# A row's tail set between the heads of the next phase: a two-layer cross-attention and mixture-of-experts kernel

## The chip, the cores and the metric

The kernel runs on one core of a Trainium2 chip. The metric is the device time of one execution in microseconds. Three runs of the kernel before gave a median of 2014.92 us (2014.47 to 2019.19).

## What is computed

Eight batch rows b of 512 tokens with 256 channels pass through two layers. Each layer is a cross-attention to 1024 context tokens with 16 heads of 16 channels, then a mixture of experts. With `LN` a layer norm:

```python
x = x + xattn0(LN(x), ctx, mask over keys)            # scores / 4, softmax, values, @ wo.T
x = x + moe0(LN(x))      # 8 experts, top 2, weights normalized; silu(gate)*up, down
x = x + xattn1(LN(x), ctx, mask == 0 -> -1e9)         # with biases
x = x + moe1(LN(x))      # 64 experts, top 8, capacity 128, plus a shared FFN of width 512,
                         # times a sigmoid gate
```

With the given masks every row attends to one chunk of 256 keys in either layer, so each loop over chunks runs once.

## The kernel before

**Phases.** `rows(l)` runs phases r = -3 to 7 for each layer. In phase r four rows are worked on (`rows_of_phase`): row r+1 is row_a, whose score maxima are found; row r is row_b, whose scores are made again, put through exp and weighed with the values; row r+2 is row_k, whose keys and values are made; row r+3 is row_q, whose front (layer norm, queries) is made. Each phase has two parts on every engine. `scores(l, r)` is a loop over chunks with the 16 heads written out; `rest(l, r)` stands behind it.

**The heads loop.** For each head TensorE makes two units of scores for the maximum (L703, in layer 0 a mask product L707 each) and two for exp (L714, L717). VectorE reduces the first kind (L1213), ScalarE does exp on the second kind (L981), TensorE multiplies the probabilities with the values (L730), and VectorE adds these to `ot` (L1203). Keys and values of row_k are made between the heads (L742, L751). The scores for the maximum go round three PSUM banks, the key products have the fourth, the scores for exp have `yy`.

**The rest.** This is a chain for row_b: the maximum is split for row_a (L1227 to L1235), transposed (L808) and kept in `mT` by ScalarE (L998); `ot` is transposed (L802), normalized (L1243), transposed (L815), multiplied with wo (L823) and added to the row (L1252, in layer 1 L1256); then come layer norm statistics, `pow` on GpSimd (L617), the normalized row (L1190), its transposes (L857), router logits (L862), top-k on VectorE (router0 from L1332, router1 from L1377), positions (L872 to L875) and slots (`dispatch`, to L1430). In layer 1 the shared feed-forward stands in it too (L887 gate and up, L1048 silu on ScalarE, L1435, L848 down). The front of row_q stands between (L830, L835, L1009 to L1026, L1262 to L1266). Logits, transposes and shared products use the banks of the scores, so TensorE does the rest between two loops.

**Loads between two loops.** SyncE's queue holds, in order, six loads of 256 KB to `q_stack` (L493), the three rows of `mT` (L497), six of 128 KB to `k_max` and six to `k_exp` (L429), `v_now` (L454), the context chunk (L461), in layer 1 the mask (L466). `k_max` and `k_exp` are single tiles, so each load waits for the last scores of the loop ahead (`wait_apart(sp, z["a_scores"], ...)`, `z["b_scores"]`). Each of these loads writes 16 partitions. In layer 0 ScalarE's queue also fills tables for later: `slot_rows` (L1033, 1.3 MB) and two `side` tables (L1037, 0.5 MB each) for each row.

**GpSimd.** It scatters each row to its experts' slots, one indirect DMA for 128 tokens and one choice (L598): 8 for a row in layer 0, 32 in layer 1. `rest` of phase r has slots ready for row r; half of its scatters stand ahead of the next loop's key split, half behind.

**Experts.** Layer 0 runs steps of 256 slots (`columns0` L896, `gate_up0` L906, `down0_`). Layer 1 runs 64 experts (`experts_load`, `experts_pe`, `experts_add`): `EW = 14` experts' weights of 384 KB are loaded ahead into `fore`, the other 50 meanwhile; outputs are added by indirect DMA into three tables (L310), and two side tables are added to the output at the end (L321), 16 DMAs of 512 KB.

Of the kernel before, what the change touches and what calls it, by code (L numbers as in the profile page):

```python
# [15 lines left out]
P = 128  # L16
# [30 lines left out]

def build(nc, a, out):
# [21 lines left out]
    EW = 14  # L70
# [3 lines left out]
    K_SPILLS = (3 * 16, 4 * 16)  # L74
    UNITS = 2 * H

    with ExitStack() as ctx:
# [6 lines left out]
        def sems(text, suffix=""):  # L84
# [29 lines left out]
        w0 = fore[:, :].rearrange("p (e n) -> p e n", e=E0)  # L114
        gu0 = w0[:, :, 0:KD * 2 * D].rearrange("p e (k f) -> p e k f", k=KD)
        down0 = w0[:, :, KD * 2 * D:].rearrange("p e (k n) -> p e k n", k=KD)
# [10 lines left out]
        keym_i = fore[:, 9472:9728].bitcast(I32)  # L127
        keym = fore[:, 9728:9984]
        key_rows = fore[:, 9984:10112].bitcast(BF16)
        down_s = fore[:, 11264:12288].rearrange("p (k n) -> p k n", k=SHK)  # L130
        mask0 = sb("mask0", [P, S // P, T], BF16)
# [23 lines left out]
        nmr_front = sb("nmr_front", [P, TT])  # L155
        stats = sb("stats", [P, TT, 6])
# [15 lines left out]
        carry = sb("carry", [P, 2, E1])  # L172
        slots = [sb(f"slots{j}", [P, TT, 8], I32) for j in range(2)]
        tok_f = sb("tok_f", [P, TT])
# [3 lines left out]
        probs = work[:, :].rearrange("p (s k t) -> p s k t", s=8, k=KT)  # L178
        on = work[:, 0:1024]
        onT = work[:, 1024:2048].rearrange("p (t k c) -> p t k c", t=TT, k=KD)  # L180
        silu = work[:, 2048:3072].rearrange("p (s t) -> p s t", s=2)
        act1 = work[:, 3072:5120].rearrange("p (k t) -> p k t", k=SHK)
# [17 lines left out]

        ew = fore[:, 0:EW * 3 * D].rearrange("p (j n) -> p j n", j=EW)
        ew_gu = [ew[:, j, 0:KD * 2 * P].rearrange("p (k f) -> p k f", k=KD) for j in range(EW)]
        ew_down = [ew[:, j, KD * 2 * P:] for j in range(EW)]

# [3 lines left out]
        banks = [sc[:, c // 2, c % 2 * 512:c % 2 * 512 + 512] for c in range(4)]  # L208
# [3 lines left out]
        y_rows = yy[:, :].rearrange("p (t n) -> p t n", t=TT)  # L212
        sc_xT = sc[:, 0, :].rearrange("p (k t) -> p k t", k=KD)
        sc_q = sc[:, 1, :].rearrange("p (m t) -> p m t", m=KD)
        m_xT = mm[:, :].rearrange("p (k t) -> p k t", k=KD)
        m_onT = mm[:, :].rearrange("p (t k c) -> p t k c", t=TT, k=KD)
        sc_oT = sc[:, :, :].rearrange("p s n -> p (s n)").rearrange("p (m c) -> p m c", c=32)
        m_pv = [mm[:, 512 * s:512 * s + 512] for s in range(2)]
        y_mT = yy[0:3 * H, 0:T // 2].bitcast(BF16)
        m_logits = [mm[:, 0:TT * n].rearrange("p (t e) -> p t e", t=TT) for n in (E0, E1 + 1)]  # L220
# [5 lines left out]
            pair_ready silu_ready act_ready y_ready y_added shared_in  # L226
# [4 lines left out]
        summed = [ctx.enter_context(nc.semaphore(f"summed_{c}")) for c in range(NTOK // 512)]  # L231
# [5 lines left out]
        common = sems("""x_loaded var_ready rstd_ready xn_ready xnT_ps xnT_ready  # L237
            router_ps router_sub router_exp chosen_ready pos_ps pos_read slots_ready row_stored
            front_loaded front_var front_rstd front_nmr front_xn front_ps front_kept q_ps q_kept q_split q_spilled q_stacked
            max_split mT_ps mT_kept max_rows oT_ps on_ready onT_ps onT_kept o_ps o_added""")  # L240

        common.update(sems("""ctx_in key_in k_ps k_kept k_step k_split v_ps v_kept v_spilled
            a_scores a_read a_step v_in b_scores exp_done pv_done ot_added tok_scattered_0 tok_scattered_1"""))
# [1338 lines left out]
```

## Time and profile before

| | |
|---|---|
| median of three runs | 2014.92 us |
| the profiled execution's own time | 2012.34 us |
| its span, first to last instruction | 2010.5 us |
| TensorE busy | 1399.2 us (70%) |
| VectorE, ScalarE, GpSimd busy | 932.9, 571.3, 676.1 us |
| mean granted TensorE clock | 0.866 of full speed |

All rows are of one profiled execution. Engine names in rows: PE is TensorE's matmul, PEld its weight load, DVE VectorE, ACT ScalarE, POOL GpSimd, SP SyncE; a q behind a name is the sequencer that issues DMAs. L numbers are lines of the kernel. A share of busy time is an average over stages with different limits, so the stages are read one by one.

### The profile page before, as it was taken

What the parts mean: (1) busy time and instruction counts of PE and PEld (TensorE: products, weight loads), DVE (VectorE), ACT (ScalarE), POOL (GpSimd) and SP (SyncE); (2) the same over time, 40 slices, a digit from 0 to 9 for tenths busy, and PEclk for the clock granted to TensorE, in tenths of its full rate; (3) what the DMA queues carried; (4) which work ended last, traced back from release to release, by engine and by line L of the source; (5) the groups of instructions that cost most, each with busy time, mean ns of one, the idle gap of its engine ahead of it and who ended that gap; (6) DMA issues with size and microseconds to landing.
All of it is one profiled execution on the core that took longest, in us unless ns stands there. A gap on an engine that the chain in (4) does not pass through costs nothing. (4 is left out here: it accounts for less than half of the span.)

```text
span 2010.5 us, 28386 instructions
## 1 busy us (share of the span) xinstructions
PE 1399.2 (70%) x7953; PEld 890.6 (44%) x7998; DVE 932.9 (46%) x2523; ACT 571.3 (28%) x1059; POOL 676.1 (34%) x620
## 2 busy tenths in 40 slices
PE   0368687787687656999825588888789788736760
PEld 0244454454444325787612245544545444425550
DVE  7254565665554332333315476576575562402220
ACT  0213333333233222222111344344253243202220
POOL 0000111211111116444411113735537326466562
PEclk9778898898797787999966799899998897869995
DMA  3453764864845624555525575572552713119998
GB/s 95 88 104 85 138 118 142 169 123 140 166 94 127 242 74 111 85 85 85 83 89 94 95 148 136 150 172 92 98 112 40 130 40 106 35 41 266 267 205 170
DMA packets 162478, 243.42 MB, mean 121 GB/s; under 512 B 25115, under 2 KB 137417, under 8 KB 157736
## 3 DMA queue, kind: packets, MB, share of 16 engines
q1 hardware_dynamic: 107400, 175.17, 38.7%
q0 software_dynamic: 38176, 47.72, 12.4%
q10 hardware_dynamic: 16768, 18.91, 3.2%
q8 instruction: 64, 1.05, 0.2%
q14 instruction: 70, 0.57, 0.1%
HBM read 146.02 MB, written 134.76 MB: 140 GB/s over the span
## 5 line engine op out<-in xcount | busy, mean ns | idle before, releaser
L1213 DVE TENSOR_REDUCE mxu<-sc 128x2 f32<-128x512 f32 x512 | 326.1, 685 | 209.8 <-PE sc L707 142.2
L598 POOL DMA_INDIRECT slot_rows<-xw_row,slots x320 | 320.8, 1002 | 243.5 <-DVE tok_f L1430 149.7
L981 ACT ACTIVATE work<-yy 128x512 f32<-128x512 f32 x512 | 279.4, 595 | 360.5 <-PE yy L714 141.5
L703 PE MATMUL sc<-k_max,q_stack 96*128 96x256 bf16 (+1 forms) x1024 | 219.1, 289 | 82.6 <-DMA k_exp<-key_scratch 17.5
L714 PE MATMUL yy<-q_stack,k_exp 102*128 102x512 bf16 x512 | 190.3, 405 | 12.9 <-ACT work L981 3.7
L703 PEld LDWEIGHTS sc<-k_max,q_stack 96*128 96x128 bf16 (+1 forms) x1024 | 96.2, 101 | 175.7 <-issue 111.8
L629 POOL DMA_INDIRECT row_table<-work,idx x72 | 111.1, 1543 | 109.0 <-DVE work L1494 98.4
L730 PE MATMUL mm<-work,v_now 128*32 128x512 f32 x1024 | 134.3, 608 | 7.0 <-ACT work L981 7.0
L613 POOL TENSOR_TENSOR rstd_front<-var_front,half 128x4 f32<-128x4 f32 x16 | 16.6, 1035 | 349.9 <-DVE var_front L1183 349.9
L906 PE MATMUL sc<-work,fore 128*128 128x256 f32 x576 | 132.6, 384 | 2.2 <-issue 1.5
L707 PE MATMUL sc<-ident_b,mask 128*128 128x128 bf16 x1024 | 129.0, 225 | 0.0
L887 PE MATMUL sc<-xnT,mask 128*128 128x512 f32 x256 | 126.6, 652 | 0.0
L906 PEld LDWEIGHTS sc<-work,fore 128*128 128x128 f32 x576 | 110.0, 192 | 20.3 <-issue 4.3
L707 PEld LDWEIGHTS sc<-ident_b,mask 128*128 x1024 | 103.6, 101 | 20.2 <-issue 1.8
L617 POOL TENSOR_TENSOR rstd<-var,half 128x4 f32<-128x4 f32 x16 | 16.3, 1022 | 269.7 <-DVE var L1183 269.7
L835 PE MATMUL sc<-fore,wq 128*128 128x512 f32 x128 | 80.3, 785 | 17.8 <-ACT fore L1015 17.8
L830 PE MATMUL sc<-consts,fore 128*128 128x128 f32 x128 | 22.7, 335 | 90.2 <-ACT fore L1009 90.1
L371 DVE TENSOR_TENSOR work<-sc,work 128x128 f32<-128x128 f32 x64 | 18.6, 291 | 141.9 <-ACT work L364 141.9
L717 PE MATMUL yy<-mask,ident_b 128*128 x211 | 82.5, 391 | 0.0
L714 PEld LDWEIGHTS yy<-q_stack,k_exp 102*128 102x128 bf16 x512 | 50.9, 100 | 70.3 <-ACT work L981 45.6
L329 PE MATMUL mm<-consts,work 128*128 128x128 f32 x128 | 27.9, 302 | 76.4 <-DMA work<-slot_rows 76.3
L887 PEld LDWEIGHTS sc<-xnT,mask 128*128 128x128 f32 x256 | 52.8, 212 | 61.5 <-issue 61.5
(223 smaller groups left out, 2238.7 us busy)
## 6 DMA issues: line engine op xcount, KB each, us to landing
q_stack<-q_scratch SPq DMA_DIRECT2D x96, 256.0 KB, 8.7
fore<-in_w SPq DMA_DIRECT2D x64, 384.0 KB, 5.6
q_scratch<-fore SPq DMA_DIRECT2D x48, 256.0 KB
k_max<-k_scratch SPq DMA_DIRECT2D x96, 128.0 KB, 11.7
k_exp<-k_scratch SPq DMA_DIRECT2D x96, 128.0 KB, 13.5
slot_rows<-blank ACTq DMA_DIRECT2D x8, 1284.0 KB, 17.3
work<-slot_rows SPq DMA_DIRECT2D x64, 160.5 KB, 4.2
work<-slot_rows SPq DMA_DIRECT2D x37, 265.0 KB, 3.1
```

What stands on the lines that cost most here:

```text
L598: pool.indirect_dma_start(out=slot_rows[l], out_offset=bass.IndirectOffsetOnAxis(ap=slots[b % 2][:, t, k:k + 1].bitcast(U32), axis=0), in_ ...
L629: pool.indirect_dma_start(out=row_table[0], in_=out0[:, j, :], in_offset=None, out_offset=bass.IndirectOffsetOnAxis(ap=idx0[:, j:j + 1].bi ...
L703: last = pe.matmul(sc_a[v % 3][:, t, :], q_a[0:rows, h, columns], k_max[0:rows, h, :], start=True, stop=bool(l))
L707: last = pe.matmul(sc_a[v % 3][:, t, c * P:(c + 1) * P], mask0[:, ds(mask + c, 1), columns].rearrange("p c t -> p (c t)"), ident_b[:, :], ...
L714: last = pe.matmul(sc_b[c], k_exp[0:ROW_END, h, c * P:(c + 1) * P], q_b[0:ROW_END, h, :], start=True, stop=bool(l))
L717: last = pe.matmul(sc_b[c], ident_b[:, :], mask0[:, ds(mask + c, 1), :].rearrange("p c t -> p (c t)"), start=False, stop=True)
L730: last = pe.matmul(m_pv[g % 2][32 * j:32 * j + 32, :], v_now[:, k, 4 * g + j, :], probs[:, 4 * (g % 2) + j, k, :], start=(k == 0), stop=(k ...
L835: last = pe.matmul(sc_q[:, m, :], wq[l][:, k, m * P:(m + 1) * P], xnT_front[:, k, :], start=(k == 0), stop=(k == KD - 1))
L887: last = pe.matmul(sc[:, j % 2, half_ * 512:half_ * 512 + 512], gu_s[:, k, m * P:(m + 1) * P], xnT[:, k, :], start=(k == 0), stop=(k == KD ...
L906: last = pe.matmul(sc[:, half_, m * 512:m * 512 + 2 * P], gu0[:, e, k, f:f + P], xgT0[:, k, :], start=(k == 0), stop=(k == KD - 1))
L981: act.activation(probs[:, h % 8, c, :], sc_b[c], ACT.Exp).then_inc(z["exp_done"], 1)
L1213: dve.tensor_reduce(mxu[:, 2 * (v % 2):2 * (v % 2) + 2, v // 2], sc_a[v % 3], AX.X, ALU.max).then_inc(z["a_read"], 1)
```

## The change

A fifth row joins each phase: row r-1 is row_c, and there is one more phase (r = -3 to 8). What `rest` did for a row behind its loop is now done for row_c inside the next phase's loop, at fixed heads. The front of row_q moves into the loop too. Only the transposes of the maximum and of `ot` and the normalization stay between two loops. Cut to its core (TensorE's side; the other engines have the same heads):

```diff
-            return [l * B + k if 0 <= k < B else None for k in (r + 1, r, r + 2, r + 3)]
+            return [l * B + j if 0 <= j < B else None for j in (r + 1, r, r + 2, r + 3, r - 1)]
...
+    PHASES = range(-3, B + 1)
...
                     for h in range(H):
...
+                        if row_c is not None:
+                            if h == 0:
+                                heads_transposed(u_c, own_c)
+                            elif h == 1:
+                                for c in range(2):
+                                    output_product(u_c, c)
+                            elif h == 6:
+                                rows_transposed(u_c)
+                            elif h == 8:
+                                logits(u_c)
+                            elif h == 12:
+                                positions(u_c)
+                            if l and h >= 9:
+                                if h % 2:
+                                    shared_gate(u_c, own_c, (h - 9) // 2)
+                                else:
+                                    shared_up(own_c, (h - 10) // 2)
                         if row_k is not None:
-                            if h < 4:
-                                keys(u_k, h)
-                            elif 6 <= h < 10:
-                                values(u_k, h - 6)
+                            if h < 2:
+                                keys(u_k, q_done, u_c, h)
+                            elif h < 4:
+                                values(u_k, h - 2)
+                        if row_q is not None:
+                            if h in (4, 5):
+                                front(u_q, h - 4)
+                            elif h in (7, 9):
+                                queries(u_q, (h - 7) // 2)
+                    if row_c is not None and l:
+                        shared_up(own_c, SHK - 1)
                     if row_b is not None:
                         for k in range(KT):
                             weighed_values(u_b, base_b, G - 1, k)
+                    if row_c is not None and l:
+                        shared_down(own_c)
```

The banks are dealt anew. Scores for the maximum have two banks instead of three, the chain has two of its own, the values' product one instead of two, keys and front share one. Probabilities have six places instead of eight:

```diff
-        sc_a = [bank.rearrange("p (t k) -> p t k", t=2) for bank in banks[0:3]]
-        kv = banks[3]
+        sc_a = [sc[:, 0, 512 * j:512 * j + 512].rearrange("p (t k) -> p t k", t=2) for j in range(2)]
+        tail = sc[:, 1, :]
+        m_pv = mm[:, 0:512]
+        kv = mm[:, 512:1024]
```

VectorE, with the heads at which it does its part; `router0` and `router1` wait inside for ScalarE's exp, which ScalarE does at head 9 behind that head's exps:

```diff
+                        if row_q is not None:
+                            if h == 0:
+                                front_statistics(st, u_q)
...
+                            elif h in (9, 11):
+                                queries_split(st, u_q, (h - 9) // 2)
+                        if row_c is not None:
+                            if h == 1 and l:
+                                dve.wait_ge(z["x_loaded"], u_c * 16 + 16)
...
+                            elif h == 2:
+                                attention_added(st, u_c)
+                            elif h == 3:
+                                statistics(st, x, mv, var, z["var_ready"])
...
+                            elif h == 8:
...
+                                (router0, router1)[l](row_c, u_c, st)
+                            elif h == 12:
+                                dispatch(row_c, u_c, l, st)
+                            if l and h >= 11 and h % 2:
+                                shared_act(own_c, (h - 11) // 2)
```

Between two loops ScalarE's queue takes over from SyncE's the loads of `q_stack`, cut into halves of eight heads (twelve of 128 KB), the rows of `mT` and the store of the row. The fills of the tables stay there, behind these. SyncE loads the next row into the single tile `x_row` inside the loop, once the store has landed:

```diff
+            def between(l, r, n, ahead):
...
+                    for half_ in range(2):
+                        heads = slice(half_ * (H // 2), (half_ + 1) * (H // 2))
+                        for g, part in enumerate(PARTS[0]):
+                            act.dma_start(q_stack[row_k % 2][DH * g:DH * (g + 1), heads, :],
+                                          q_scratch[row_k % B, part][:, heads, :]).then_inc(z[f"q_stacked_{half_}"], 16)
+                if row_a is not None:
...
+                    act.activation(mT[:, :], y_mT, ACT.Copy).then_inc(z["mT_kept"], 1)
...
+                    act.dma_start(q_stack[row_a % 2][ROW_MAX:ROW_END, :, :], mT[:, :]).then_inc(z["max_rows"], 16)
...
+                    act.dma_start(tokens(row_table[l], row_c), x[:, :, :]).then_inc(z["row_stored"], 16)
```

In layer 1 ScalarE's silu of the shared products stands at heads 10, 12, 14 and behind the loop, between exps. TensorE waits for `y_added` ahead of the transposes of `ot`. The row normalization of the chain moves from VectorE to ScalarE (head 5), the zeroing of `ot` from VectorE to GpSimd.

GpSimd's scatters of a row all stand behind its part of the loop that follows the one in which the slots were made:

```diff
+                for r in PHASES:
...
+                    if r == B:
+                        scatter(row_c - 1, range(0, 1))
+                    scores(r)
+                    if r >= 2:
+                        scatter(row_c - 1, range(1 if r == B else 0, TT))
                 scatter(l * B + B - 1, range(TT))
```

Experts of layer 1: 28 weight places instead of 14, the added ones in `q_stack`, `k_max`, `k_exp` and `ot`, loaded in the last three phases. The slots' token numbers are copied to a tile `eid`, so a load of `xg` no longer waits for the add of eight experts ago. The side tables' DMAs wait for all eight of the table ahead instead of their own piece.

```diff
-    EW = 14
+    EW_FORE = 12
+    EW = EW_FORE + 16
...
-                    sp.wait_ge(ey_added[(e - EU) % NT], (e - EU) // NT * 16 + 32)
...
+                if k:
+                    pool.wait_ge(summed[k - 1], NTOK // 512 * 16)
                 for c in range(NTOK // 512):
-                    if k:
-                        pool.wait_ge(summed[c], k * 16)
```

## Rows read from the trace of the kernel before

**Rows 1.** The page: busy time of each engine; slices of TensorE, its clock and DMA.

```profile
PE 1399.2 (70%) x7953; PEld 890.6 (44%) x7998; DVE 932.9 (46%) x2523; ACT 571.3 (28%) x1059; POOL 676.1 (34%) x620
```

**Rows 2.** Windows: us, busy of PE, PEld, DVE, ACT, POOL; PEclk, DMA share, GB/s.

```profile
239.20:276.80 37.60, 37.31 (x301) 22.19 (x304) 20.67 (x34) 17.74 (x33) 6.74 (x8) 0.99 0.31 92
276.80:314.20 37.40, 18.99 (x116) 12.41 (x115) 22.07 (x90) 8.68 (x14) 6.03 (x6) 0.78 0.93 177
1374.00:1404.60 30.60, 28.42 (x172) 13.43 (x176) 22.96 (x39) 18.47 (x35) 13.73 (x15) 0.94 0.29 88
1404.60:1455.70 51.10, 40.47 (x170) 25.30 (x162) 27.75 (x87) 13.79 (x21) 26.98 (x26) 0.93 0.63 108
```

**Rows 3.** Timeline of ScalarE, copies of the maxima (mT), first and last of a run of phases.

```profile
130.41 0.59 ACT L998 ACTIVATE mT<-yy 48x512 bf16<-48x512 bf16 x1 [9.09 <-PE yy L808]
206.30 0.59 ACT L998 ACTIVATE mT<-yy 48x512 bf16<-48x512 bf16 x1 [4.77 <-PE yy L808]
589.25 0.59 ACT L998 ACTIVATE mT<-yy 48x512 bf16<-48x512 bf16 x1 [4.77 <-PE yy L808]
664.16 0.59 ACT L998 ACTIVATE mT<-yy 48x512 bf16<-48x512 bf16 x1 [4.77 <-PE yy L808]
1104.00 0.59 ACT L998 ACTIVATE mT<-yy 48x512 bf16<-48x512 bf16 x1 [9.83 <-PE yy L808]
1171.33 0.59 ACT L998 ACTIVATE mT<-yy 48x512 bf16<-48x512 bf16 x1 [5.69 <-PE yy L808]
1572.63 0.59 ACT L998 ACTIVATE mT<-yy 48x512 bf16<-48x512 bf16 x1 [5.33 <-PE yy L808]
1648.40 0.59 ACT L998 ACTIVATE mT<-yy 48x512 bf16<-48x512 bf16 x1 [4.77 <-PE yy L808]
```

**Rows 4.** Windows of queue loads alone: q_stack, then k_max and k_exp, then fills.

```profile
283.00:293.00 10.00, 7.12 (x30) 5.03 (x31) 8.13 (x28) 4.28 (x7) 1.06 (x2) 0.90 0.95 111
297.00:303.00 6.00, 2.41 (x20) 2.08 (x18) 3.44 (x5) 2.40 (x3) 1.76 (x2) 0.85 0.98 137
306.00:314.00 8.00, 0.54 (x14) 0.45 (x14) 4.55 (x38) 0.23 (x1) 0.00 (x0) 0.50 1.06 331
```

**Rows 5.** Timeline of SyncE's and ScalarE's DMA issues between two loops of layer 0.

```profile
280.68 3.58 SPq L493 DMA_DIRECT2D q_stack<-q_scratch  x6
298.53 9.59 ACTq L1037 DMA_DIRECT2D side<-blank  x1
```

**Rows 6.** Groups by line, TensorE, layer 1 between two loops (1404.6 to 1455.7).

```profile
L887 PE MATMUL sc<-xnT,mask 128*128 128x512 f32 x32 | 15.9, 655 | 0.0
L848 PE MATMUL yy<-fore,work 128*128 128x256 f32 x32 | 7.2, 382 | 1.4 <-DVE work L1435 1.4
L835 PE MATMUL sc<-fore,wq 128*128 128x512 f32 x8 | 3.7, 605 | 1.1 <-ACT fore L1015 1.1
L830 PE MATMUL sc<-consts,fore 128*128 128x128 f32 x8 | 1.1, 279 | 1.3 <-ACT fore L1009 1.3
```

**Rows 7.** Timeline of VectorE, layer 0: router from its first reduce to positions.

```profile
308.43 0.18 DVE L1336 TENSOR_REDUCE small<-r 128x4 f32<-128x32 f32 x1 [6.37 <-ACT r L1042]
312.55 0.19 DVE L1370 TENSOR_TENSOR xw_row<-r,small 128x32 f32<-128x32 f32 x1
```

**Rows 8.** Lines: ScalarE's table loads ahead of silu and exp, layer 1.

```profile
L981 ACT ACT_TABLE_LOAD  x8: 1283/1283/1283, 1121.6 to 1684.2; - x8
```

**Rows 9.** Timeline of GpSimd: scatter of the last row, layer 0, layer 1 last.

```profile
750.82 0.97 POOL L598 DMA_INDIRECT slot_rows<-xw_row,slots  x1 [11.26 <-DVE tok_f L1430]
1752.19 0.17 DVE L1430 TENSOR_SCALAR tok_f<-tok_f 128x4 f32<-128x4 f32 x1
```

**Rows 10.** Windows of the end: last scatter, experts of layer 1, sum of side tables.

```profile
1752.00:1793.00 41.00, 10.21 (x40) 7.01 (x38) 3.27 (x9) 0.83 (x2) 31.22 (x33) 0.71 0.06 14
1795.00:1958.00 163.00, 113.63 (x768) 92.37 (x768) 44.63 (x128) 42.35 (x128) 96.85 (x63) 0.96 0.94 236
1962.00:2008.00 46.00, 0.00 (x0) 0.00 (x0) 0.00 (x0) 0.00 (x0) 13.28 (x16) 0.50 0.93 183
```

More of the change, by code:

```diff
@@ L46, in fill, with finish @@
         self.engine.sem_inc(self.sem, self.stride - self.n)
+    def finish(self):
+        assert self.n < self.stride
+        if self.n:
+            self.settle()
+        self.engine.sem_inc(self.sem, self.stride - self.n)
 def build(nc, a, out):
@@ new lines, in queries @@
+                def queries(u, m):
+                    if m == 0:
+                        pe.wait_ge(z["front_kept"], u * 2 + 2)
+                    else:
+                        pe.wait_ge(z["q_kept"], past("q_kept", u * 2 + 1))
+                    for k in range(KD):
+                        last = pe.matmul(kv, wq[l][:, k, m * P:(m + 1) * P], xnT_front[:, k, :],
+                                         start=(k == 0), stop=(k == KD - 1))
+                    last.then_inc(z["q_ps"], 1)
@@ new lines, in heads_transposed @@
+                def heads_transposed(u, own):
+                    if l:
+                        wait_apart(pe, s["y_added"], own + 1)
+                    else:
+                        wait_apart(pe, z["router_sub"], past("router_sub", u))
+                    for t in range(TT):
+                        pe.wait_ge(z["on_ready"], row_c * TT + TT)
+                        for k in range(KD):
+                            last = pe.transpose(t_onT[:, t, k, :], on[:, t * D + k * P:t * D + (k + 1) * P], ident)
+                        if t % 2:
+                            last.then_inc(z["onT_ps"], 1)
@@ new lines, in shared_gate @@
+                def shared_gate(u, own, j):
+                    if j == 0:
+                        pe.wait_ge(z["router_sub"], past("router_sub", u + 1))
+                    else:
+                        pe.wait_ge(s["silu_ready"], own * SHK + j)
+                    for k in range(KD):
+                        last = pe.matmul(t_gate, gu_s[:, k, j * P:(j + 1) * P], xnT[:, k, :],
+                                         start=(k == 0), stop=(k == KD - 1))
+                    last.then_inc(s["gate_ready"], 1)
@@ L921, in rows @@
             def rows(l):
-                for r in range(-3, B):
-                    if r > -3:
-                        scores(l, r)
-                    rest(l, r)
+                n, ahead, _ = chunks(pe, l)
+                first = None if l else first_chunk(pe, 0)
+                for r in PHASES:
+                    scores(l, r, n, ahead, first)
+                    between(l, r, n, ahead)
             rows(0)
@@ L1059, in rows @@
             def rows(l):
-                for r in range(-3, B):
-                    if r > -3:
-                        scores(l, r)
-                    rest(l, r)
+                n, ahead, _ = chunks(act, l)
+                for r in PHASES:
+                    scores(l, r, n, ahead)
+                    between(l, r, n, ahead)
             rows(0)
```

1018 lines of the change are left out of this document (532 added, 486 removed).

## The prediction

> **What bounds the kernel now.** I read the page first: TensorE leads with 70%, a mean over stages [rows 1]. So I cut the span by windows. In a heads loop of layer 0 TensorE is busy 37.3 of 37.6 us; from the last exp scores to the next scores pass 37.4 us with 19.0 busy, and the DMA engines work for 93% of them [rows 2]. In layer 1 the loop takes 30.6 us (28.4 busy) and what lies between two loops 51.1 us, with 40.5 busy [rows 2]. The copies of the maxima mark the phases: five phases of layer 0 take (589.25 - 206.30) / 5 = 76.6 us each, five of layer 1 (1572.63 - 1171.33) / 5 = 80.3 [rows 3]. So TensorE idles some 20 us a phase in layer 0 and some 11 in layer 1; that is all the change can reach there. The ends differ: after layer 1 GpSimd scatters the last row for 41 us, then the experts take 163 us with DMA at 0.94, then the side tables 46 us at 0.93 [rows 10].
>
> **What is moved, layer 0.** Between two loops remain the transposes of `ot` and of the maximum, 2.3 us. The rest of TensorE's 19.0, less the last values' product, is about 15.5; the query products ran there at a clock of 0.78, in layer 1 at 0.93 in 3.7 us [rows 2, 6], so I take 14 inside the loop. Heads and chain: 37.4 + 14 = 51.4.
>
> What the chain had hidden now stands bare: the loads. `k_max` and `k_exp` still wait for the last scores of the loop, `q_stack` too. In pieces of 128 KB they are 12 + 12 = 24. Alone on the queue, `q_stack` moved 111 GB/s with the engines 95% busy, the k tiles 137 GB/s at 98% [rows 4]: 0.96 us a piece. From above, one after another: 24 x 0.96 + 1 to start = 24 us. From below: they now come from two queues, 12 deep each; if these double the rate, 12 x 0.96 + 1 = 12.5. For doubling speaks that the same engines moved 331 GB/s of other things 3 us later [rows 4]; against it, that the engines' time was full at the low rate. No row has two queues with such loads, and neither end is nearer: I take 18, with room for ScalarE's issues. These are now ahead of its `mT` copy: six took SyncE 3.6 us [rows 5], twelve 7.2. Behind them come the rows of `mT`, the store and the fills, whose last issue held ScalarE 9.6 us [rows 5]. The first exp can thus come up to 2 us after the loads. The context chunk, needed at head 0, stands on SyncE's queue behind the k tiles, the values and the next front row; TensorE has head 0's scores and the first transposes to do meanwhile, 3 us, so I cost it at nothing; without that cover it costs these 3.
>
> The Trainium skill (DMA: Bandwidth & Descriptors, Issuing engines are not separate DMA queues) says that DMAs of several issuing engines run on the same 16 DMA engines and interleave, and that only sequencer time is saved. By that the upper end, 24, would hold; it is the first rival.
>
> **Stalls inside the loop.** Each engine keeps one fixed order. Worst is head 8: VectorE waits in the router for ScalarE's exp, behind head 9's exps, then needs 4.3 us (308.43 to 312.74) [rows 7]; all that time the reduces of head 9 queue behind, and with two banks TensorE stops at head 10. Its own work meanwhile is about 4 us: some 3 us lost. Query splits, `dispatch`, the late row (stored, then loaded again into one tile) and the fills: 2 more. I take 5 a phase (1 if all has slack, 10 if each collision counts). Layer 0: 51.4 + 18 + 5 = 74.4 against 76.6.
>
> **Layer 1.** TensorE's work moved is 40.5 - 2.3 - 1.0 = 37.2, most in the shared products, 15.9, and down, 7.2 [rows 2, 6]; these are bounded by TensorE before and after. Loop: 28.4 + 37.2 = 65.6. Shared up and down, the values' product, the wait for `y_added` (2) and transposes cover 13.4 of the 18 us of loads, so 4.6 stay open; with transposes 2.3 and the wait 2: 74.5. Silu now alternates with exp: there is one table load for exp a phase today [rows 8] and one for silu; there will be eight in all, 1.28 us each, 7.7 us more on ScalarE, which has them spare but makes scores for exp wait once or twice. With the router 5 in all: 79.5 against 80.3. GpSimd's 32 scatters, 41 us [rows 10], its key split and the zeroing of `ot` fit in that; they would cost only in a phase under 55. So layer 1's steady phases gain almost nothing.
>
> **Ends.** The first interval has no row_c: layer 0 37.4 + 4.7 (front, queries) + 18 + 2 = 62 against 75.9; layer 1 28.4 + 4.7 + 18 + 4 = 55 against 67.3 [rows 3]. Then four full phases, one without front (less 4.8), one also without keys (less 5). Layer 0: -14, 4 x -2.2, -7, -10; layer 1: -12, 4 x -0.8, -5.5, -6. The tail, from the last mark to the slots: 86.7 us in layer 0, 103.8 in layer 1 [rows 3, 9]. Two phases take its place. Layer 0: loads for exp 10, loop 37, between 5, chain alone 31 = 83 (-4). Layer 1: 4 + 56 + 34 = 94 (-10); but GpSimd has 32 scatters of row 6 still ahead of the last 32, in the last phase, which sets it back 12: +2. Lead-in, phases -3 to -1: the same serial chain, and the loop of -1 carries the next front: +5 in each layer.
>
> **Experts.** 14 of 64 loads of 384 KB leave the stage, 5.5 MB of 38.5 (163 us at 236 GB/s) [rows 10]; DMA is busy for 0.94 of it. From above, if time goes by bytes: 5.5 / 38.5 x 163 = 23; from below 0, if the chain of adds into three tables sets the pace. Both limits are near here, so I take 12. The dropped wait for the add helps the same way. The loads themselves fall where DMA works 6% [rows 10]. `eid` costs 64 copies on an idle VectorE, nothing. The side sum waits once for eight DMAs to land: +3. Experts of layer 0: unchanged.
>
> **Sum.** Layer 0 -44, layer 1 -25, lead-ins +10, experts -12, side +3: -68. The profiled execution took 2012.34, so 1944; the median of the runs is 2.6 higher. I forecast **1947 us**.
>
> **Rivals.**
>
> *The loads do not overlap* (24 instead of 18). Price 6 us in each of 7 intervals of both layers, 84: 2031. It decides from 68 / 14 = 4.9 us more, a gap of 23. For it: engines 95 to 98% busy under these loads [rows 4]. Against: 331 GB/s shortly after. This is the case on the slow side.
>
> *The fixed order stops TensorE.* If the router, splits, silu tables and slots each collide, 10 instead of 5: 14 x 5 = 70, 2017, no change. For it: VectorE's 43 and ScalarE's 26 us a phase must fall at the right heads. Against: both have 30 us spare.
>
> *Loads at twice the rate and slack in the order*: a gap of 12.5 and stalls of 2. In layer 0 the next to be late is then ScalarE's queue (7.2 of issues, the copy, the fills), which lets go only some 2 us from the gap; in layer 1 4.6 go: 7 x (2 + 3) + 7 x (4.6 + 3) = 88, 1859. Both first rivals together: 2100.
>
> *It doesn't do what it says*: only if row_c's work still waited for the loop's end; the diff puts it between heads, so no chance of its own.
>
> **Numbers.** Forecast 0.43 (own range 1900 to 1990), loads in a row 0.22, order 0.12, double rate 0.18, both bad 0.05. About 0.3% (6 us) is what a measurement here can tell from no change. Faster: 0.43 + 0.18, a third of the order case and a few hundredths of the load case, 0.67. Same 0.07. Slower 0.26. The range, 1865 to 2045, leaves out the both-bad case and the outer part of the double-rate one.
>
> **What would show it.** Marks of `mT` 74 and 79 us apart. From the last exp scores of a loop to the first scores of the next, 18 us in layer 0 and 18 in layer 1, with TensorE at work for 11 of these; above 22 the first rival holds. DMA GB/s there well over 137 if two queues help. TensorE's idle time before L703-like scores laid to VectorE's reduces at heads 9 to 11, 3 us a phase. Experts of layer 1 near 150 us. The forecast is wrong if layer 0's phases don't shorten, or if idle time inside the loops is above 10 us.

## The result: 4.5% slower, and the profile after

The changed kernel takes 2109.32 us (median of 4 runs, 2106.57 to 2111.62) where the kernel before took 2017.06 in the same set: a ratio of 1.0455, 95% interval 1.0432 to 1.0479. The forecast was 1947, with a range of 1865 to 2045. It missed in size and in sign. Its profiled execution has a span of 2107.7 us against 2010.5, 97.2 us more. Kernels that were run four times or more lie within 0.8% from their fastest to their slowest run; where one run is given, a difference under that is not clear. The page shows TensorE as busy as before, in a longer span, and who is waited for:

```profile
PE 1397.8 (66%) x7998; PEld 894.4 (42%) x7998; DVE 886.0 (42%) x2547; ACT 656.2 (31%) x1214; POOL 697.0 (33%) x636
...
L745 PE MATMUL sc<-k_max,q_stack 96*128 96x256 bf16 (+1 forms) x1024 | 231.3, 296 | 333.3 <-DMA k_exp<-k_scratch 139.3
```

TensorE's 1397.8 us are those of [rows 1]. The scores for the maximum now have 333.3 us of idle time before them, 139.3 of it in layer 0 until `k_exp` has landed.

The same copies of the maxima as in [rows 3], timeline of ScalarE:

```profile
155.51 0.59 ACT L1193 ACTIVATE mT<-mm 48x512 bf16<-48x512 bf16 x1 [13.18 <-PE mm L977]
...
225.01 0.59 ACT L1193 ACTIVATE mT<-mm 48x512 bf16<-48x512 bf16 x1 [6.78 <-issue]
...
663.01 0.59 ACT L1193 ACTIVATE mT<-mm 48x512 bf16<-48x512 bf16 x1 [5.51 <-issue]
...
741.42 0.59 ACT L1193 ACTIVATE mT<-mm 48x512 bf16<-48x512 bf16 x1 [1.92 <-PE mm L977]
...
1190.61 0.59 ACT L1193 ACTIVATE mT<-mm 48x512 bf16<-48x512 bf16 x1 [11.38 <-PE mm L977]
...
1253.41 0.59 ACT L1193 ACTIVATE mT<-mm 48x512 bf16<-48x512 bf16 x1 [6.99 <-issue]
...
1676.17 0.59 ACT L1193 ACTIVATE mT<-mm 48x512 bf16<-48x512 bf16 x1 [8.84 <-PE mm L977]
...
1755.19 0.59 ACT L1193 ACTIVATE mT<-mm 48x512 bf16<-48x512 bf16 x1 [8.84 <-PE mm L977]
```

Five phases of layer 0 take (663.01 - 225.01) / 5 = 87.6 us each, where 76.6 were read before and 74.4 forecast; five of layer 1 take (1676.17 - 1253.41) / 5 = 84.6, against 80.3 and 79.5. With the last slots (written at 823.97 and 1859.91), the first add of an expert (1920.41; 1804.89 before) and the start of the side sum (2056.59; 1962.91 before) the whole difference can be laid out by stage, in us:

| stage | forecast | measured |
|---|---|---|
| lead-in of layer 0, to the first mark | +5 | +25.1 |
| layer 0, first to eighth mark | -40 | +52.2 |
| tail of layer 0, to its last slots | -4 | -4.1 |
| lead-in of layer 1, to its first mark | +5 | +13.4 |
| layer 1, first to eighth mark | -27 | +20.2 |
| tail of layer 1, to the first add of an expert | +2 | +8.7 |
| experts of layer 1 | -12 | -21.8 |
| side sum | +3 | +3.5 |
| sum | -68 | +97.2 |

Now the place that misses most, one gap and one loop of layer 0. Windows, with the columns of [rows 2] (us, busy time of each engine, granted clock, DMA share, GB/s):

```profile
391.90:416.90 25.00, 4.19 (x36) 2.39 (x37) 4.48 (x16) 1.26 (x3) 1.80 (x1) 0.64 1.01 135
416.90:434.00 17.10, 14.76 (x64) 10.77 (x64) 4.79 (x14) 3.58 (x6) 1.04 (x1) 0.62 0.92 267
434.00:481.50 47.50, 44.15 (x336) 26.20 (x334) 32.12 (x94) 23.52 (x46) 12.40 (x13) 0.93 0.19 60
```

The first line is the gap from the last exp scores to the next scores: 25.0 us, TensorE busy for 4.2 of them, the DMA engines for all, at 135 GB/s. Six such gaps in layer 0 are 24.5 to 27.4 us long, at 130 to 138 GB/s; 18 were forecast, and the 24 of the first rival were the upper end. The gap ahead of them, the first, is 19.3 us. The next two lines are the loop. Its first 17 us run at a granted clock of 0.62, which means mostly at the lower of the two levels (1.2 GHz of 2.4), after 20 us in which TensorE stood still; then it is 0.93. This loop is the lowest: over the first 17 us of the seven loops behind a gap the clock is 0.84, 0.73, 0.64, 0.62, 0.72, 0.74 and 0.80. The row of TensorE's timeline at its start, and the queues that feed it (SyncE's, then ScalarE's, from the next gap):

```profile
416.90 0.40 PE L745 MATMUL sc<-k_max,q_stack 96*128 96x256 bf16 x1 [20.00 <-DMA k_exp<-k_scratch]
```

```profile
481.10 3.36 SPq L460 DMA_DIRECT2D k_max<-k_scratch  x6
484.88 2.71 SPq L460 DMA_DIRECT2D k_exp<-k_scratch  x6
...
482.00 5.74 ACTq L1187 DMA_DIRECT2D q_stack<-q_scratch  x12
487.84 0.59 ACT L1193 ACTIVATE mT<-mm 48x512 bf16<-48x512 bf16 x1 [5.64 <-issue]
```

All 24 pieces have been asked for by 487.7, 6 us after the loop's end, and land at 508.9. So neither queue is late. The rate is. In layer 1 the gap from scores to scores is 20.1 us the first time and then 25.3 to 29.9, but there the shared products lie in it:

```profile
1413.20:1438.60 25.40, 15.02 (x78) 9.87 (x78) 8.13 (x24) 6.39 (x8) 7.07 (x7) 0.90 0.99 188
1438.60:1509.30 70.70, 65.98 (x322) 35.73 (x322) 44.40 (x113) 39.57 (x66) 39.91 (x41) 0.94 0.50 134
```

The second line is a loop with all its chain up to the end of the down product: 70.7 us, as forecast (65.6 and 5 of stalls), with 66.0 busy (65.6).

The end of the program, windows from the last slots to the first add, the experts, and the side sum, beside [rows 10]:

```profile
1859.91:1920.40 60.49, 20.16 (x84) 14.68 (x84) 5.22 (x14) 3.56 (x9) 37.92 (x39) 0.66 0.12 31
1920.40:2056.59 136.19, 107.31 (x732) 91.61 (x730) 46.62 (x188) 39.89 (x121) 98.60 (x64) 0.97 0.97 234
2056.59:2107.70 51.11, 0.00 (x0) 0.00 (x0) 0.00 (x0) 0.00 (x0) 13.53 (x16) 0.50 0.85 164
```

GpSimd still has 39 scatters to issue there, 7 of the row before among them, and the experts follow 7.8 us later behind their slots than before (60.5 us for 52.7).

### The profile page after: what moved, and what is told of

Same layout as the page of the kernel before. It is cut to its first block and busy times, and to the rows that moved or that the text cites. A ratio compares the mean times of both kernels' runs of the same rounds, so it can differ in the third digit from the quotient of the medians.

```text
span 2107.7 us, 29908 instructions
## 1 busy us (share of the span) xinstructions
PE 1397.8 (66%) x7998; PEld 894.4 (42%) x7998; DVE 886.0 (42%) x2547; ACT 656.2 (31%) x1214; POOL 697.0 (33%) x636
## 3 DMA queue, kind: packets, MB, share of 16 engines
q1 hardware_dynamic: 95066, 140.82, 26.7%
## 5 line engine op out<-in xcount | busy, mean ns | idle before, releaser
L745 PE MATMUL sc<-k_max,q_stack 96*128 96x256 bf16 (+1 forms) x1024 | 231.3, 296 | 333.3 <-DMA k_exp<-k_scratch 139.3
L647 POOL DMA_INDIRECT slot_rows<-xw_row,slots x320 | 313.4, 979 | 115.6 <-issue 95.1
L659 POOL MEMSET ot<- 128x2048 f32 x16 | 28.9, 1805 | 369.9 <-PE sc L991 369.9
L749 PE MATMUL sc<-ident_b,mask 128*128 128x128 bf16 x1024 | 138.6, 234 | 0.0
L749 PEld LDWEIGHTS sc<-ident_b,mask 128*128 x1024 | 108.4, 106 | 22.5 <-issue 5.7
L761 PE MATMUL yy<-mask,ident_b 128*128 x256 | 106.0, 414 | 0.0
L1019 PE MATMUL yy<-fore,work 128*128 128x256 f32 x288 | 70.8, 389 | 12.8 <-DVE work L1654 12.0
L820 PE MATMUL mm<-fore,wq 128*128 128x512 f32 x128 | 68.5, 662 | 7.8 <-ACT fore L1086 2.7
L787 PE MATMUL mm<-fore,wk 128*128 128x256 f32 x128 | 49.3, 529 | 35.1 <-DMA fore<-in_ctxT 34.7
L341 POOL DMA_INDIRECT side<-work,eid x42 | 64.7, 1540 | 23.1 <-DVE work L410 20.3
```

The lines of the kernel that those rows point to most:

```text
L647: pool.indirect_dma_start(out=slot_rows[l], out_offset=bass.IndirectOffsetOnAxis(ap=slots[b % 2][:, t, k:k + 1].bitcast(U32), axis=0), in_ ...
L745: last = pe.matmul(sc_a[v % 2][:, t, :], q_a[0:rows, h, columns], k_max[0:rows, h, :], start=True, stop=bool(l))
L749: last = pe.matmul(sc_a[v % 2][:, t, c * P:(c + 1) * P], mask0[:, ds(mask + c, 1), columns].rearrange("p c t -> p (c t)"), ident_b[:, :], ...
L761: last = pe.matmul(sc_b[c], ident_b[:, :], mask0[:, ds(mask + c, 1), :].rearrange("p c t -> p (c t)"), start=False, stop=True)
L820: last = pe.matmul(kv, wq[l][:, k, m * P:(m + 1) * P], xnT_front[:, k, :], start=(k == 0), stop=(k == KD - 1))
L1019: last = pe.matmul(yy[:, 512 * j:512 * j + D], act0[:, k, j * P:(j + 1) * P], down0[e][:, k, :], start=(k == 0), stop=(k == KD - 1))
```

## The experiments

Theory A says that the bytes of `k_max`, `k_exp` and `q_stack` bind the gap, and that TensorE pays once more for standing still, by its clock. Theory B says that the order of the chain between the heads costs the time and that the loads are only the last to come.

### Loads cut to one head a piece, in both kernels

```diff
-                        sp.dma_start(dst[DH * g:DH * (g + 1), :, :],
-                                     k_scratch[r, ds(i, 1), part, :, :, :].rearrange("c d h t -> d (c h) t")
+                    heads = slice(0, H if l == 0 and r == 0 else 1)
...
+                        sp.dma_start(dst[DH * g:DH * (g + 1), heads, :],
+                                     k_scratch[r, ds(i, 1), part, :, heads, :].rearrange("c d h t -> d (c h) t")
```

(and the same for `q_stack`, one head of each half).

> The changed kernel with every load of k_max, k_exp and q_stack cut to one head a piece (an eighth or a sixteenth of the bytes, as many DMAs), but for the first fill of each tile; the scores of the other heads are thus of old keys and queries, which is left out of the computation. In the changed kernel 25 us pass from the last exp scores to the next scores in layer 0 and 27 in layer 1, where 18 were forecast. Theory A (the bytes of these loads bind the gap, and the idle TensorE comes back at a lower granted clock): the gap falls to 8 to 10 us in layer 0 and to 19 or 20 in layer 1, TensorE's busy time in a loop of layer 0 falls from 57 to about 52, and the whole to about 1880. Theory B (the chain between the heads, its fixed order and its waits cost the time, the loads are only the last to come): the gap loses 5 us at most, the loops stay 61 to 65 us long, and the whole stays above 2030.

> The kernel before with the same loads cut to one head a piece, again but for each tile's first fill; the scores of the other heads are left out of the computation in the same way. Theory A says that there the chain of the row hid the loads, so only the lead-ins and first intervals gain: 1975 to 2000. If the loads bound the kernel before as well, it gains 5 us or more in each of 14 phases: below 1950.

The changed kernel fell to 1908.34 us (one run), the kernel before to 1974.12 (one run; unchanged, 2014.27 in the same set). So these bytes cost the changed kernel 201 us and the kernel before 40: the chain of the row had been most of their cover. The 40 are not in the lead-ins, where they were expected. Between the first and the eighth mark of layer 0 the kernel before falls from 533.8 to 495.9 us, its gap there from 37.4 to 31.3; in layer 1 these marks stay where they are (544.4 and 542.1). The 6 us a gap come by ScalarE. In the kernel before it stood for 9.6 us at the issue of a fill, behind these loads [rows 5], and the router's exp, which VectorE waits for [rows 7], came behind that. With small loads the same issue takes 1.4 us, and the exp waits for VectorE instead:

```profile
360.50 1.37 ACTq L1039 DMA_DIRECT2D side<-blank  x1
364.12 0.23 ACT L1044 ACTIVATE r<-r 128x32 f32<-128x32 f32 x1 [2.69 <-DVE r L1336]
```

So in layer 0 the loads had cost time even before the change, through a fill on another engine's queue; moving that fill was not tried. A gap and a loop of layer 0 of the changed kernel, windows:

```profile
354.40:363.00 8.60, 4.21 (x37) 2.40 (x37) 4.47 (x16) 1.23 (x3) 1.80 (x1) 0.91 0.25 54
363.00:424.80 61.80, 54.34 (x391) 34.84 (x398) 36.63 (x108) 26.89 (x52) 13.43 (x14) 0.90 0.41 121
```

The gap is 8.6 us, and TensorE does the loop's work in 54.3 us where it took 14.76 + 44.15 = 58.9 behind a gap of 25. The forecast for this run was 1880, so theory A stands with 30 us over. Where they are can be read from the phases: with small loads five of layer 0 take 70.2 us in the changed kernel and 71.7 in the kernel before, five of layer 1 70.5 and 81.5. So even without loads the chain between the heads gains next to nothing in these phases of layer 0, and 11 us a phase in layer 1.

### One queue instead of two

```diff
-                            act.dma_start(q_stack[row_k % 2][DH * g:DH * (g + 1), heads, :],
-                                          q_scratch[row_k % B, part][:, heads, :]).then_inc(z[f"q_stacked_{half_}"], 16)
+                                sp.dma_start(q_stack[row_a % 2][DH * g:DH * (g + 1), heads, :],
+                                             q_scratch[row_a % B, part][:, heads, :]).then_inc(z[f"q_stacked_{half_}"], 16)
```

> The changed kernel with the twelve q_stack pieces issued by SyncE ahead of k_max, as in the kernel before, instead of ScalarE. If the rate is that of the 16 DMA engines whoever issues (theory A), the gap stays at 24 to 27 us in layer 0 and the whole within 20 us of 2109. If the two queues of the changed kernel did overlap in part (its gap is far from 24 only because of something else), it grows by 6 us or more an interval, to 2190 or more.

2120.38 us (one run), 11 more than the changed kernel, which is within what single runs differ by, and within the 20 us expected. The gap is 25.5 to 27.5 us in layer 0. All twelve `q_stack` pieces and then the twelve of k stand in SyncE's list:

```profile
487.17 6.83 SPq L479 DMA_DIRECT2D q_stack<-q_scratch  x12
494.60 2.73 SPq L460 DMA_DIRECT2D k_max<-k_scratch  x6
```

Two queues are worth some 1 us in each of the six later gaps of layer 0, nothing on the mean in those of layer 1, and 7 to 8 us in the first of each layer (27.5 us for 19.3, 27.0 for 20.1). The phases between are no longer for it: five of layer 0 take 86.1 us each (87.6 with two queues), five of layer 1 84.2 (84.6). The lower end of the prediction, 12.5 us, in which two queues doubled the rate, did not come. The Trainium skill (DMA: Bandwidth & Descriptors, Issuing engines are not separate DMA queues) says that DMAs of several issuing engines interleave on the same 16 DMA engines. The runs agree, with later gaps that differ by 1 us.

The DMA share has to be read with care, though. Here are 20 us inside a gap, first of the changed kernel, then of this one:

```profile
395.00:415.00 20.00, 1.90 (x16) 1.66 (x16) 2.52 (x9) 0.59 (x1) 1.80 (x1) 0.60 1.02 131
490.00:510.00 20.00, 1.91 (x16) 1.68 (x16) 2.52 (x9) 0.10 (x1) 1.80 (x1) 0.66 1.04 179
```

At the same share the second moves 179 GB/s. The same 24 pieces take 1 us longer there, and ScalarE's fills of the tables, no longer behind its `q_stack` pieces, move in the same time. So a share of 1.0 means that the engines are taken, not that they move all they can.

### The same bytes, spread over the partitions

```diff
-                        sp.dma_start(dst[DH * g:DH * (g + 1), :, :],
+                        sp.dma_start(dst[g:6 * DH:6, :, :],
-                            act.dma_start(q_stack[row_k % 2][DH * g:DH * (g + 1), heads, :],
+                            act.dma_start(q_stack[row_k % 2][g:6 * DH:6, heads, :],
```

> The changed kernel with the rows of the six pieces interleaved: piece g goes to partitions g, g+6, g+12 and so on instead of 16 neighbours, the same in q_stack, k_max and k_exp, so that the products are the same sums. The same DMAs and bytes, another place in SBUF. If the low rate (120 to 140 GB/s with the DMA engines 0.99 busy) comes of 16 neighbouring partitions at a time, the gap falls towards 14 us in layer 0 and the whole to about 1980; if it comes of the 8 KB rows or of the reading side, nothing changes: within 10 us of 2109.

> The kernel before with the same interleaving. The loads were mostly hidden there (it lost 40 us with small loads), so at most 25 us: 1990 to 2017, and no more than 3 us less if the place of the rows does not set the rate.

The changed kernel took 1962.01 us, 0.9750 of the kernel before (0.9713 to 0.9786); the kernel before with the same edit 1959.66 (one run; 2015.5 unchanged). The same DMAs and the same bytes to other rows of SBUF give the changed kernel 147 us and the kernel before 56, twice the 25 that were expected for it at most. Of these, 38 lie between the marks of layer 0, as with small loads, and 16 in the two lead-ins, where the run with small loads had left the first fills whole. Windows of a gap inside its loads and of the loop behind:

```profile
356.00:370.00 14.00, 3.01 (x28) 1.96 (x20) 3.25 (x11) 0.59 (x1) 1.80 (x1) 0.80 0.95 248
```

```profile
371.10:434.80 63.70, 56.98 (x391) 35.65 (x398) 37.02 (x108) 26.92 (x52) 13.45 (x14) 0.89 0.35 107
```

248 GB/s where there were 130 to 138, and the whole gap 16.5 us instead of 25. So the low rate came of the place: 16 neighbouring partitions for each piece. The Trainium skill (SBUF — State Buffer, Door 1: The DMA port swizzle) has the rule: a DMA's rate depends on how many of SBUF's 16 ports its partitions reach, four partitions to a port slot, so that partitions 0 to 15 reach 4 ports, with 104 GB/s measured there. The 111 GB/s of `q_stack` alone [rows 4] are close to that figure; the 130 to 138 of the k tiles and of the mixed gap lie above it, and no run took apart why. What the runs do show is the direction: the same pieces laid to partitions far apart moved at 248.

With the rate mended in both, the changed kernel is no faster than the one before: 1962 and 1960. Its phases are 77.2 us in layer 0 (72.3 in the kernel before with the same edit) and 75.5 in layer 1 (81.4).

### The loads in two halves

```diff
+                            wait_apart(sp, z["a_scores"], past("a_scores", u_a * UNITS - UNITS // 2 + 1))
+                            load_keys(k_max, z["k_max_in"], r + 1, i, 0)
...
+                            wait_apart(sp, z["a_scores"], past("a_scores", u_a * UNITS))
+                            load_keys(k_max, z["k_max_in"], r + 1, i, 1)
...
+                    if v == UNITS // 2:
+                        wait_apart(pe, z["k_max_in"], (2 * own_a + 2) * K_LOADS[l])
```

(and so for `k_exp` and `q_stack`; ScalarE copies `mT` before it asks for its half.)

> The changed kernel with k_max, k_exp and q_stack loaded in two halves of eight heads: the first half as soon as the heads before it in the running loop have released it, the second at the loop's end, and waited for at head 8. All bytes are moved, nothing is left out. Theory A: about half the loads now run beside the last heads and the other half beside the first ones of the next loop; the gap falls to 8 to 12 us in layer 0 and to about 19 in layer 1, with the clock's return the whole is 1900 to 1950. Theory B: 2060 or more, since the order of the chain remains. Rival of its own: the first half comes no earlier than the loop's end, because SyncE waits for the split queries and issues 18 to 24 DMAs at 0.46 us, and the gap falls by only 5 us: 2030.

2031.63 us (median of 8), 1.0086 of the kernel before (1.0060 to 1.0112). That is the rival of its own, forecast at 2030. The first half leaves too late, behind the stores of the split queries, on a queue that works in order (SyncE; that loop ends at 377.2):

```profile
369.87 1.62 SPq L545 DMA_DIRECT2D q_scratch<-fore  x2
373.83 2.67 SPq L478 DMA_DIRECT2D q_stack<-q_scratch  x6
377.09 2.75 SPq L461 DMA_DIRECT2D k_max<-k_scratch  x6
```

So the second kernel of this kind stores the split queries one phase later, and changes some more of the order with it (which of these gave what was not taken apart):

> The kernel in halves with SyncE's order changed: the split queries are stored one phase later, behind the keys' and values' stores, so that the first halves can leave at head 8; in layer 0 ScalarE stores the finished row at the head of its list between the loops, and the load of the next row into x_row goes ahead of the second halves; the queries of row 0 are stored by ScalarE, so that the first context chunk is not behind them; the experts' weights are asked for behind a phase's loads. Theory A (loads that come late bind): from 2031 to 1930 to 1970, phases of layer 0 near 71 and of layer 1 near 72, as with small loads, and the first mark of mT 10 us sooner in each layer. Theory B (what is left is the order between the heads): 2015 or more.

1982.44 us, 0.9845 (0.9819 to 0.9870). The five phases of layer 0 are 71.6 us, and the gap is gone. But three phases of layer 1 had become 90 us long, with a wait of 14 us at head 1, of which TensorE's row and VectorE's row tell the cause:

```profile
1237.11 1.20 PE L768 MATMUL sc<-k_max,q_stack 99*128 99x256 bf16 x4 [13.65 <-DVE mxu L1454]
```

```profile
1234.17 1.08 DVE L1368 BATCH_NORM_STATS2 stats<-fore 128x6 f32<-128x256 f32 x3 [17.05 <-DMA fore<-row_table]
```

TensorE waits for a reduce of VectorE, but VectorE stands at the statistics of the next row, which my own edit had put last on SyncE's queue. One load moved ahead:

```diff
+                        if row_q is not None:
...
+                            sp.dma_start(x_front, tokens(source, row_q)).then_inc(z["front_loaded"], 16)
                         if row_c is not None:
...
                             sp.dma_start(x[:, :, :], tokens(source, row_c)).then_inc(z["x_loaded"], 16)
```

> The second kernel in halves with one load moved: the next row for the front goes ahead of the load into x_row and the second halves. Three phases of layer 1 were 90 us long there, with 14 us in which VectorE waited for this load at head 1 while all its reduces queued behind. Theory A: these phases fall to 73 to 76, the whole to 1930 to 1945. If they stay near 90, something else of the order binds.

1898.83 us (one run; 2007.29 unchanged in its set), 31 below the lower end of what was expected. That one place in a queue had cost some 80 us: 52 between the marks of layer 1 (553.2 to 501.4) and 27 between those of layer 0 (492.2 to 464.9).

> The same with the rows of the pieces interleaved over partitions 0 to 95, as in the kernel that took 1962. The loads are mostly hidden by the halves already, so theory A adds only the lead-ins and what the loads take from others: 1900 to 1930. If both remedies add up in full (147 us by the interleaving, 170 by the halves), 1800.

1869.63 us (median of 6), 0.9299 of the kernel before (0.9266 to 0.9331). It is the fastest kernel of this study, 240 us under the change as given, and all of the work is in it. Its phases are 63.9 us in layer 0 (68.2 with the halves alone) and 76.4 in layer 1 (75.3), and TensorE is busy for 74% of its span. It beat the 1900 to 1930 expected, since the halves alone had already come to 1899.

### The independent parts on the kernel before

> The kernel before with the change's expert part alone: 28 places for the experts' weights (14 as today, 14 more in q_stack, k_max and k_exp once the last row's scores are done), the target rows copied to eid so that a row block's load no longer waits for its add. Theory A: the stage is bound by its bytes; 22 us less, as between the two traces (158.0 to 136.2 from the first add to the side sum), so about 1995. Theory B: the adds or what follows the slots take it back: 2010 to 2017.

> The kernel before with the two independent parts: the experts' part (23 us less) and the interleaved rows (56 us less). They touch different stages, so they add up: 1930 to 1945. It shows what the change's main part, the chain between the heads, is worth when the loads are no longer slow: against 1962 for the changed kernel with interleaving it would be a loss of 20 to 30 us.

With the 28 places and `eid` alone the kernel before took 1992.29 us, 0.9891 (0.9863 to 0.9919), 23 less, as expected. The window from the first add to the side sum is 138 us long, with DMA at 0.96:

```profile
1803.08:1941.53 138.45, 105.99 (x732) 91.16 (x730) 46.63 (x188) 39.89 (x121) 98.94 (x65) 0.97 0.96 230
```

With the interleaved rows as well it took 1940.87, 0.9656 (0.9623 to 0.9689). The changed kernel with the same rows stands at 0.9750, some 20 us more, as was expected. The expectation laid this to the chain between the heads, but by stage the two profiles say something else. Between the marks of layer 0 the changed kernel is 18 us longer (515.6 and 498.0), between those of layer 1 36 shorter (506.2 and 542.0). Its two lead-ins are 34 us longer (23 and 11), and from the last mark to the end it takes 12 more, where the late scatters lie. So once the rate is mended, the change gains 18 us between the marks even with loads that wait for the loop's end, and the lead-ins and the end take back 46.

The fastest kernel, with the halves, is 71 us under this one (1869.63 and 1940.87, measured together). The halves were not tried in the kernel before, so how much of the 71 needs the moved chain stays open.

### The queries of row 0

```diff
-                        if row_q is not None:
+                        if row_q is not None and r > -3:
                             wait_apart(sp, z["q_split"], past("q_split", u_q + 1))
...
+                    if r == -3:
+                        wait_apart(act, z["q_split"], past("q_split", u_q + 1))
+                        for part in range(3):
+                            act.dma_start(q_scratch[row_q % B, part].rearrange("d (m h) t -> h d m t", m=KD),
+                                          q_parts[:, part, :, :]).then_inc(z["q_spilled"], 16)
```

> The changed kernel, only the split queries of row 0 stored by ScalarE in the first phase of each layer instead of SyncE. The first mark of mT came 25 us later than before in layer 0 and 13 in layer 1. Theory: SyncE waited for these queries before it asked for the first context chunk, and the keys of row 0 started at 77 instead of 63 us; so the first marks come 8 to 13 us sooner and the whole is 2085 to 2100. Rival: the lead-in is bound by the queries' landing and the loads behind them, and nothing is gained.

2089.86 us (median of 4), 1.0395 of the kernel before (1.0347 to 1.0442), 12 to 19 us less than the change as given (by the ratios 1.0455 and 1.0395, or by the medians). The two intervals just overlap, so the marks below are the better evidence. In the kernel before, the context was asked for at 42 us and the keys began at 63:

```profile
42.12 0.43 SPq L461 DMA_DIRECT2D fore<-in_ctxT  x1
...
63.11 1.97 PE L742 MATMUL sc<-fore,wk 128*128 128x256 f32 x8 [2.12 <-ACT fore L1026]
```

In the changed kernel SyncE waits for the split queries, and only then asks for the context that the first keys need; first its queue, then TensorE's row:

```profile
66.83 2.45 SPq L527 DMA_DIRECT2D q_scratch<-fore  x3
...
72.21 0.39 SPq L495 DMA_DIRECT2D fore<-in_ctxT  x1
```

```profile
76.88 1.62 PE L787 MATMUL mm<-fore,wk 128*128 128x256 f32 x3 [13.20 <-DMA fore<-in_ctxT]
```

With ScalarE storing them the keys begin at 65.45:

```profile
65.45 1.97 PE L787 MATMUL mm<-fore,wk 128*128 128x256 f32 x8 [1.78 <-ACT fore L1097]
```

and the first mark of layer 0 comes 12 us sooner (143.8 for 155.5); in layer 1 the stretch from the last mark of layer 0 to its first is 8 us shorter (440.9 for 449.2).

## Why the prediction was wrong, step by step

- **The step that failed: 18 us for the loads between two loops.** Of the two ends, 12.5 came from a rate that doubles on two queues and 24 from the rate of the k tiles, taken for all 24 pieces. `q_stack`'s own row, 111 GB/s, makes its twelve pieces 1.18 us each, and the upper end 12 x 1.18 + 12 x 0.96 + 1 = 26.7; the gaps came out at 24.5 to 27.4. The middle was taken because no row had two queues at once. But [rows 4] had the DMA engines at 0.95 to 0.98 at the low rate, which a second queue did not mend; the 331 GB/s beside them were other transfers, to other places. The row that was nearest was the load's own. Seven gaps between the marks of layer 0 (19.3 to 27.4) are 172 us, where 126 were forecast: 46 of the 92 by which that stage missed. In layer 1 12.4 to 15.6 us pass from the end of the down product to the next scores (1426.1 to 1438.6 in the row above) instead of 9. The seven intervals there are 7.8, 10.7, 3.5, 3.3, 4.8, 7.7 and 9.3 us over the forecast, 47 in all. The largest, 90.2 us for 79.5, starts with the gap of 29.9: the loop ahead of it has no row_c, so no shared product covers its loads.
- **The second: heads and chain of layer 0 in 51.4 us.** Measured: 56.3 to 58.9 busy in the four full loops, 58.9 in the one from 416.9 on. The stretch between two loops had been read at a clock of 0.78, and I took it that the chain would run faster inside the loop. But the bared gaps lower the clock at the loop's start. With small loads the loop's work took 54.3; the second kernel in halves, without a gap, gives 53.4. So 2 to 5 us a phase go with the gap, which I lay to the clock (no run changed the clock alone), and 2 to 3 were too little for the chain. Over the seven intervals of layer 0 the loops are 374 us busy where 336 were forecast, and idle for 39 where 32 were: 38 and 7 or 8 of the other 46 us. In this kernel the price of a bared wait was the wait and what the clock took after it.
- **The rival "loads in a row"** had the mechanism and the 24 us, at a chance of 0.22. Its time, 2031, was still 78 us short, since it left the loop's clock, the lead-ins and layer 1's remainder as they stood in the forecast. The both-bad case (2100) was left out of the range; it comes near the right time by other terms, among them 10 us of stalls a phase that did not occur; that is chance.
- **Stalls of 5 us a phase:** 4.9 to 6.7 idle in the four full loops of layer 0, 0 to 8.8 in the other three. That held for the full loops. The largest piece is the one forecast, the reduces behind the router at head 10: 3.1 us in the loop from 416.9 on.
- **Layer 1 inside the loop:** 70.7 and 66.0 busy, against 70.6 and 65.6. Held.
- **Lead-ins, +5 each: +25.1 and +13.4.** I had called the chain the same and looked only at the loop that carries the next front. Moving SyncE's stores past the context load was in the diff; 12 us of layer 0's 25 hang on it, as the run with row 0's queries shows. Of the other 13, 11.5 lie in the loop before the first mark, which carries the front and the queries now: it is 34.3 us long (118.25 to 152.55), 22.8 in the kernel before (104.39 to 127.16). In layer 1, 8 of the 13 hang on the same stores. Nothing was tried on the rest.
- **Tails:** layer 0 to 0.1 us; layer 1 missed by 7. There two misses go opposite ways. From the last mark to the slots 94 us were forecast, and 104.7 pass (103.8 before): the chain gained nothing there. The setback by the scatters, priced at 12, is 7.8.
- **Experts:** -21.8, near the upper bound of 23, not the 12 in the middle. DMA at 0.94 was again the row to go by: with an engine that full, time went by bytes (the dropped wait for the add is in it too and was not tried alone).
- **Side sum:** +3.5 for +3.

Twice the same habit cost me: between two ends far apart I took the middle, where a row at 0.94 to 0.98 busy pointed at one of them. The first cost the sign, the second was a gain of 10 us given away.

## What to carry to other kernels

Before work is moved off a stretch, ask what it had hidden there, and price the transfers bare at the rate of their own rows; uncovered, the loads cost the changed kernel 201 us where they had cost 40, and their release point (the loop's end) had not moved with the work. Where DMA engines are full at half the rate of other transfers, look at where in SBUF the pieces land; interleaving the rows of a contraction changed nothing in the sums here, as both operands carry the same order. On a queue that issues in order the place of one load can be worth 80 us, and the wait that it causes shows under another engine's name.

## What the runs showed of the hardware that was not expected

- Pieces of 16 neighbouring partitions from two queues: 130 to 138 GB/s with the DMA engines at 1.0. The same pieces at every sixth partition of 96: 248 GB/s at 0.95. From one queue, with fills of tables beside them: 179 GB/s in all at 1.04, and gaps 1 us longer.
- TensorE came back from 16 to 22 us of idle time at a granted clock of 0.62 to 0.84 over the next 17 us. A loop with the same work and no gap ahead of it had 0.97 over its whole length (window of the second kernel in halves):

```profile
345.50:412.50 67.00, 53.44 (x393) 33.35 (x397) 38.32 (x114) 26.45 (x52) 15.24 (x15) 0.97 0.59 152
```

What stays open is why layer 1's phases are 76.4 us in the fastest kernel and 70.5 with small loads, and what the halves would give in the kernel before; no run took that apart.
